# Expert weight slabs requested in the expert stage, FFN weights requested tile by tile, and a third PSUM place in the third join

**Profile.** How to read it: one execution, slowest core, us unless ns; L and a number is a source line. 1 busy time by engine, 2 the same in 40 slices (tenths; PEclk the granted TensorE clock), 3 DMA queues, 4 the chain that set the end, 5 groups by cost and what they waited for, 6 DMA issues and landing times. The chain is left out here.

```text
span 3681.0 us, 46656 instructions; the slowest of 8 cores (3617.5 to 3681.0 us)
## 1 busy us (share of the span) xinstructions
PE 2789.1 (76%) x16360; PEld 1463.7 (40%) x16360; DVE 1410.9 (38%) x1695; ACT 1287.9 (35%) x1722; POOL 781.6 (21%) x775
## 2 busy tenths in 40 slices
PE   4999976688786659888969898990056725699998
PEld 2333322322222347566746676760022312344343
DVE  3465555455554511111111111117878844110011
ACT  3467654366564401111101111113644524312221
POOL 1133330244542022111211121213035520000000
PEclk8999988888898879899989999995578868799999
DMA  7100017300002844778593845119311165510011
GB/s 159 27 1 1 1 29 206 115 1 1 1 1 58 249 87 89 146 147 152 107 182 84 161 95 113 36 36 319 137 26 24 20 114 171 120 46 18 29 46 40
DMA packets 83391, 312.43 MB, mean 85 GB/s; under 512 B 26336, under 2 KB 27232, under 8 KB 73056
## 3 DMA queue, kind: packets, MB, share of 16 engines
q0 software_dynamic: 42560, 169.79, 25.7%
q1 hardware_dynamic: 40608, 139.66, 10.7%
HBM read 774.23 MB, written 78.64 MB: 232 GB/s over the span
## 5 line engine op out<-in xcount | busy, mean ns | idle before, releaser
L1277 PE MATMUL M_pg<-M_xT,M_w 128*128 128x256 bf16 x2944 | 377.9, 285 | 122.9 <-DMA M_w<-b_w,B_widx 122.8
L1305 ACT ACTIVATE M_gs<-M_pg 128x512 f32<-128x512 f32 x184 | 109.9, 597 | 895.3 <-PE M_pg L1277 895.3
L1333 DVE TENSOR_TENSOR M_g<-M_gs,M_pg 128x512 bf16<-128x512 f32 x184 | 126.6, 688 | 750.4 <-PE M_pg L1287 750.4
L1277 PEld LDWEIGHTS M_pg<-M_xT,M_w 128*128 128x128 bf16 x2944 | 296.6, 102 | 180.7 <-issue 128.8
L1287 PE MATMUL M_pg<-M_xT,M_w 128*128 128x256 bf16 x2944 | 361.8, 277 | 0.0
L1256 PE MATMUL M_py<-M_w,M_g 128*128 128x512 bf16 x1472 | 332.6, 379 | 0.0
L325 ACT ACTIVATE B_E<-B_pss 128x1024 bf16<-128x1024 f32 (+1 forms) x320 | 276.4, 897 | 146.2 <-PE B_pss L305 144.3
L325 ACT ACTIVATE A_E<-A_pss 128x1024 bf16<-128x1024 f32 (+1 forms) x320 | 274.5, 899 | 112.1 <-PE A_pss L305 110.9
L1287 PEld LDWEIGHTS M_pg<-M_xT,M_w 128*128 128x128 bf16 x2944 | 294.2, 100 | 40.4
L1237 POOL DMA_INDIRECT M_w<-b_w,B_widx x92 | 91.2, 991 | 850.7 <-PE M_py L1256 838.6
L1489 PE MATMUL D_psi<-D_U,D_wi 128*128 128x512 bf16 x1024 | 244.9, 382 | 8.3 <-DMA D_bt<-d_BT 8.3
(11 more groups left out here) (281 smaller groups left out, 4060.9 us busy)
## 6 DMA issues: line engine op xcount, KB each, us to landing
xm<-J_x SPq DMA_DIRECT2D x48, 512.0 KB, 4.6
ys<-M_yo SPq DMA_DIRECT2D x46, 512.0 KB, 4.4
J_x<-xm SPq DMA_DIRECT2D x32, 512.0 KB, 7.1
A_x<-xin SPq DMA_DIRECT2D x16, 512.0 KB, 5.8
J_x<-xin SPq DMA_DIRECT2D x16, 512.0 KB, 6.2
res<-J_u SPq DMA_DIRECT2D x16, 512.0 KB, 4.0
B_r<-res SPq DMA_DIRECT2D x16, 512.0 KB, 6.2
M_w<-b_w POOLq DMA_DIRECT2D x4, 2048.0 KB, 28.3
```

What stands on the lines that cost most here:

```text
L1277: mm = t.matmul(pg[2 * m % 3][:, f * BT:(f + 1) * BT], wsl[s][:, dt * 512 + (2 * fp + f) * 128:dt * 512 + (2 * fp + f + 1) * 128], xT[j % ...
L1305: s.activation(out=gs[m % 2][:], in_=pg[2 * m % 3][:], func=AF.Silu).then_inc(sil_done.h, 1)
L1333: v.tensor_tensor(out=gb[n % 2][:, (m % 2) * 512:(m % 2 + 1) * 512], in0=gs[m % 2][:], in1=pg[(2 * m + 1) % 3][:], op=ALU.mult).then_inc(g ...
```

**Timings so far.**

| | us |
|---|---|
| time, median of 3 runs (lowest to highest) | 3686.39 (3666.34 to 3745.16) |
| the profiled execution's own time | 3682.7 |
| its span, slowest core (5) | 3681.0 |
| spans of the 8 cores | 3617.5 to 3681.0 |
| PE busy | 2789.1 (76%) |
| DVE busy | 1410.9 (38%) |
| ACT busy | 1287.9 (35%) |
| POOL busy | 781.6 (21%) |

**Task.**

```python
x = x + ln(attention(ln(x)))                 # stages A, J1: 16 heads of 64, causal
x = x + ln(moe_block(ln(x)))                 # stages B: GQA attention, then
#   h = rmsnorm(x2); the best 2 of 8 experts for each token, weights renormalised
#   out += (silu(h @ w1[e].T) * (h @ w3[e].T)) @ w2[e].T * weight     FFN = 2048
x = x + ln(time_mix(ln(x)))                  # stage C: k, v, r products, a running
#   softmax recurrence over time, y = r * wkv, then  y @ W_o.T        (J3)
x = x + ln(ffn_with_lora(ln(x)))             # stage D: router, then
#   relu(x @ wi.T + wi_b + lora_e) @ wo.T + wo_b                      FFN = 4096
```

**Modification.** Where three sets of requests are made, and the PSUM places of the join.

1. The slabs 2 and 3 of expert 0 are no longer requested at the start of the routing stage but by the GpSimd queue of the expert stage, behind the gathers of the rows of block 0 and ahead of everything else of that queue.
2. In the third join part n of D_wi is requested when tile 4n of x is done (1, 5, 9, 13 tiles done), and no longer all four with the landing of W_o.
3. The third join has three PSUM places of 128 x 1024 f32 for its product and waits for the tile three back. The first join keeps two.

```diff
@@ stage_join
-            py = [K.ps(es, f"{tag}_py{i}", [128, D]) for i in range(2)]
+            NY = 3 if values is None else 2
+            py = [K.ps(es, f"{tag}_py{i}", [128, D]) for i in range(NY)]
...
-            return py[i % 2] if src is not None else yb[i % 3]
+            return py[i % NY] if src is not None else yb[i % 3]
...
-                    if late:
-                        g.wait_ge(*w_ld(1))
-                    for tile, source, sig in late:
+                    for n, (tile, source, sig) in enumerate(late):
+                        g.wait_ge(*x_done(4 * n + 1))
                         g.dma_start(out=tile, in_=source).then_inc(sig.h, 16)
...
-                        if k >= 2:
-                            t.wait_ge(*x_done(k - 1))
+                        if k >= NY:
+                            t.wait_ge(*x_done(k - NY + 1))
                         for h in range(2):
                             for dt in range(NDT):
-                                mm = t.matmul(py[k % 2][:, h * 512:(h + 1) * 512],
+                                mm = t.matmul(py[k % NY][:, h * 512:(h + 1) * 512],
@@ stage_moe
-def stage_moe(K, hrow, w13, w2, wsl, w_ld, w2_ld, w_idx, x_idx, ys):
+def stage_moe(K, hrow, w13, w2, wsl, w_ld, w2_ld, w_idx, x_idx, ys, fetch):
...
                 rows_of(0)
+                for part, source, sig in fetch:
+                    g.dma_start(out=part, in_=source).then_inc(sig.h, 16)
                 for j in range(NB):
                     if j + 1 < NB:
                         rows_of(j + 1)
@@ build_fused_program
         stage_route(K, L, pri, route, w12, slots, w_idx, x_idx,
-                    slab(1) + slab(2) + slab(3))
+                    slab(1))
...
-        stage_moe(K, hrow, WB["w13"], WB["w2"], wsl, wsl_ld, w2_ld, w_idx, x_idx, ys)
+        stage_moe(K, hrow, WB["w13"], WB["w2"], wsl, wsl_ld, w2_ld, w_idx, x_idx, ys, slab(2) + slab(3))
```

**After the run.** Change in run time: -0.5%.

The kernel after the change took 3670.37 us (median of 19 runs) beside 3674.84 us for the kernel before (19 runs of its own, the three above among them). The ratio is 0.995, with a 95% interval of 0.9928 to 0.9972: 18 us faster, between 10 and 26.

The account below looks back on a forecast made before the run. The prediction took routing as bound by VectorE's chain and the expert stage's first product as on the path. Its terms, 35 - 18 - 18 + 4, gave plus 3 us, so 3689 us, range 3645 to 3725.

Parts of the forecast that it names:

- the loss of one place: Start of the expert stage: two slabs requested ahead of the empty gathers delay the first product to about 1370, plus 35 us.
- the gain of the other: Third join: minus 18 for the wait for x, minus 18 for the third PSUM place, some 4 given back.
- the loads lie hidden beside the routing work: Routing stage before the change: last slab lands at about 1326, just ahead of the first row gather at 1327.35.
- the routing stage gains nothing: Routing stage: fewer slab requests there save no time, as its chain is VectorE's.
- 35 us of new waiting: Start of the expert stage: first product waits behind two slabs of 19 us each, plus 35 us on the path.
- plus 3: Whole kernel: sum of the forecast's terms, 35 - 18 - 18 + 4, in us, giving 3689 us.
- GpSimd's queue served in order: Start of the expert stage: transfers land one behind the other, about 19 us a slab, so empty gathers signal behind slabs.
- faster case: Expert stage: the queue lets empty gathers pass the slabs, only the join's 32 us count, about 3654 us; no own chance given.
- The wait for x: Third join: ScalarE's one 18.1 us wait while FFN parts fill the DMA engines nearly vanishes when they are spread, minus 18.
- gave 4 back: Third join: stores and loads of x that fall into an FFN part's transfer cost some 4 us.
- The third place: Third join: a third PSUM place removes half of VectorE's 36.5 us of waiting for the product, minus 18.
- the forecast of 32 us: Third join: its whole gain, minus 18 for x and minus 18 for the third place, with 4 given back.

**Why the prediction was wrong.**

Forecast were 3689 us, 3 us slower than before, with the loss of one place cancelling the gain of the other. Measured were 3670.37 us beside 3674.84 before, a ratio of 0.995, 18 us faster.

**The main cause of the gain is the third join.** From its first product to the first of the FFN it took 172.2 us before and 143.8 after (means of 8 cores). With the join's two parts alone (FFN weights requested tile by tile, three PSUM places) it took the same 143.8; with only the slabs moved it kept its 172.3, and the first expert product came 6 us later.

**The step that failed: "the loads lie hidden beside the routing work", and with it "the routing stage gains nothing".** The forecast saw the three slabs land at 1326 and the first gather go out at 1327.35, and took this for a load that was just in time, with a routing stage bound by VectorE. It was the other way about: the gather went out because the slabs had landed. VectorE had finished at 1297; GpSimd's DRAIN at the end of the routing block lasted 55.2 us, to 1326.3, and held every engine. With one slab in that block the DRAIN lasts 19.0 us and the block ends at 1297. The forecast's 35 us of new waiting were right (the first product waits 37.2 us), but 29 us of old waiting went with them, and the net cost is 6.3 us where 35 stood in the sum. This alone moves the sum from plus 3 to minus 26. The page of the kernel before had a hint: GpSimd's first gather had been idle for 56 us, put down to its own queue, in a stage that was thought to be VectorE's. Two things in the same microsecond deserve the question which released the other.

**GpSimd's queue served in order: right, as far as the runs show.** The empty gather in front of the first product signalled 37 us late behind two slabs. With the slabs requested behind it, it signalled at once (1.45 us of waiting, first product 34.9 us sooner), and the empty gather of slab 2, sent behind the transfers of slab 3, made the product of slab 2 wait 23.07 us. The Trainium skill, page "DMA: Bandwidth & Descriptors", section "Queues, rings and completion order", says of the rings of SyncE and ScalarE that on each DMA engine descriptors are consumed in ring order; GpSimd's queue behaved in the same way here, with these waits. The forecast's faster case, 3654 us with the empty gathers passing the slabs, did not occur.

**The wait for x: right in kind, but half of its gain was missing.** The forecast took off 18 us for the one long wait for x and gave 4 back, a gain of 14. The wait was 21.0 us in the mean of the cores (18.1 is the slowest core's) and 13.4 us of it remained, a gain of 7.6. With the FFN parts spread but two PSUM places, only 0.8 us remained; the third place brought the rest back. What TensorE loses by a lower clock was not in the forecast: behind the long wait a product took 6.01 us in place of 3.61.

**The third place: right, with a half that was guessed.** The forecast took off half of VectorE's 36.5 us of waiting for the product, 18. VectorE's waiting for TensorE went to nothing behind the first tile, a tile went from 6.78 to 5.72 us, and by the tiles alone the join became 17.1 us shorter. The places alone shortened it by 14.5, as the wait for x grew by 6.2 us and slow products no longer counted.

The account closes on the stretch of 15 tiles (means of the 8 cores). Before, 14 tiles of 6.78 us and a last one of 5.71 make 100.6; with 21.0 of waiting that is 121.6, and the remaining 4.0 of the 125.6 measured are slow products. After, two tiles of 4.86, one of 5.16 and 12 of 5.72 make 83.5; with 13.4 of waiting that is 96.9, and 97.3 were measured. For the join the forecast of 32 us stands beside 28.4 measured, and in part by luck: 6 us too much for the wait for x stand against 4 us of slow products that were not in the sum. The sign was turned by the start of the expert stage alone.

**What to carry to other kernels.**

A request made early in a block is not hidden if the issuing engine drains at the block's end: look at the drain rows of the sequencers at each stage's end, and compare them with the last compute of the stage, before calling a load free. When a load is moved, count what waited for it at the old place as well as what will wait at the new one, and in a queue served in order put cheap signals ahead of large transfers. Two cures of one stage need not add up (here 22.7 and 14.5 us gave 28.4): a faster loop can eat the lead that its loads had.

**What the runs showed of the hardware.**

- The DRAIN of GpSimd's sequencer lasted until its own transfers had landed: 55.2 us behind three slabs, 19.0 and 19.4 us behind one. On the other engines it took 0.1 to 1.6 us in the same block.
- In the third join of the kernel before, a 512 KB load of x by SyncE took 3.8 to 5.0 us once the FFN parts had landed. While the 2 MB parts of GpSimd's queue were landing, one transfer of SyncE came through with each of the last three. A store requested at 3011.1 landed at 3030.4 (the second part at 3030.2), a store requested at 3020.5 at 3043.7 (the third part at 3043.5), and a load requested at 3030.5, behind that store in SyncE's queue, at 3056.8 (the fourth part at 3056.5), after 26.3 us. From 3030.5 to 3043.7 the two queues moved the same number of packets, but GpSimd's (q0) are four times as large as SyncE's (q1); packets, MB, share of the 16 engines:

```profile
q0 software_dynamic: 145, 2.11, 90.3%
q1 hardware_dynamic: 147, 0.54, 10.7%
```

  By the Trainium skill, page "DMA: Bandwidth & Descriptors", section "Queues, rings and completion order", a DMA engine takes turns between queues, packet by packet. The trace agrees, with 145 packets beside 147: an even turn by packets gave SyncE a fifth of the bytes.
